# Moving the Toeplitz block loads of a depthwise convolution from SyncE's DMA queue to ScalarE's

## The diff under test

The function that loads a tw block takes the engine that issues as an argument and has no wait of its own any more. The first four blocks are still issued by SyncE. The others are issued by ScalarE, right after the instruction that evicts the second fill of the block whose slot is reused; that eviction has already waited for the matmuls of that fill. SyncE's step no longer has tw loads or their waits. Slots, sizes and bytes are as before.

```diff
@@ a_fill
             a.activation(agg_out[:, DB % 2, at:at + 3, :].rearrange("p s n -> p (s n)"), p_dw[:, 0:3 * PR],
                          ACT.Copy).then_inc(dw_ev, 1)
+            if F % SB_FILLS == SB_FILLS - 1 and F // SB_FILLS + TW_SLOTS < 2 * FILLS // SB_FILLS:
+                load_tw(a, F // SB_FILLS + TW_SLOTS)
@@
-        def sp_load_tw(sp, SB):
+        def load_tw(eng, SB):
             sb_ = SB % (FILLS // SB_FILLS)
-            wait(sp, dw_mm, SB_FILLS * (SB + 1 - TW_SLOTS))
             for i in range(2):
                 for p0, p1 in ((0, S - 1), (S - 1, S)):
-                    sp.dma_start(tw[S * i + p0:S * i + p1, SB % TW_SLOTS, i, :, :],
-                                 ins["w_toep"][p0:p1, SB_CH * sb_:SB_CH * sb_ + SB_CH, :]).then_inc(tw_in[SB % TW_SLOTS], 16)
+                    eng.dma_start(tw[S * i + p0:S * i + p1, SB % TW_SLOTS, i, :, :],
+                                  ins["w_toep"][p0:p1, SB_CH * sb_:SB_CH * sb_ + SB_CH, :]).then_inc(tw_in[SB % TW_SLOTS], 16)
@@ sp_step
             for F in fills.get(g, ()):
-                if F % SB_FILLS == 0 and F // SB_FILLS + TW_SLOTS - 1 < 2 * FILLS // SB_FILLS and F > 0:
-                    sp_load_tw(sp, F // SB_FILLS + TW_SLOTS - 1)
                 QB = F // QB_FILLS + 1
@@ sync program
             for SB in range(TW_SLOTS):
-                sp_load_tw(sp, SB)
+                load_tw(sp, SB)
```

## What the kernel has to compute

```python
qkv = conv1x1(gn(x), w_qkv)                      # 768 channels
agg = conv1x1_grouped(conv5x5_depthwise(qkv, w_dw), w_pw)   # 48 groups of 16
qkv = concatenate([qkv, agg], axis=1)            # 96 heads
q, k, v = split(qkv); q = relu(q); k = relu(k); v = append(v, ones)
vk  = einsum('bhds,bhes->bhde', v, k)
out = einsum('bhde,bhes->bhds', vk, q)
out = out[:, :, :-1] / (out[:, :, -1:] + 1e-15)
y   = batchnorm(conv1x1(out, w_proj))
```

## Baseline

| | |
|---|---|
| Time, median of 3 runs | 1951.59 us (1949.77 to 1953.18) |
| Profiled execution: its time, its span | 1959.19 us, 1957.4 us |
| Busy of the span: PE / DVE / ACT / POOL | 88% / 65% / 50% / 16% |
| Fills (PE L427) | x3072 matmuls, 192.9 us busy, from 474.9 to 1233.1 us |
| Eviction of p_dw (ACT L695) | x256, 106.4 us, mean 416 ns |
| tw loads | 256 DMAs of 110.2 KB and 256 of 2.3 KB, on SyncE |
| Queue q1 (SyncE's) / q10 (ScalarE's) | 225.95 MB / 38.54 MB |

### One profiled run, no edit

One profiled execution on the slowest core, in us unless ns is written; L12 is line 12 of the kernel. 1 busy time (PEld: TensorE's weight loads), 2 busy tenths in 40 slices (PEclk: granted clock), 3 DMA queues, 4 the chain that ended last, 5 costly groups with the idle time before them and its releaser, 6 DMA issues. The chain is left out here.

```text
span 1957.4 us, 43415 instructions
## 1 busy us (share of the span) xinstructions
PE 1714.9 (88%) x16396; PEld 1143.8 (58%) x16396; DVE 1275.5 (65%) x2887; ACT 975.2 (50%) x2581; POOL 308.9 (16%) x269
## 2 busy tenths in 40 slices
PE   1699999999999999999877888998998459999998
PEld 1355555555655555556655666666666236667666
DVE  4577777777556555644234344777777669999995
ACT  0254544454545444545333444545445127777776
POOL 1000000001111111100211211000000025555553
PEclk9899999999999999999888999999999659999999
DMA  3112222226557576647989888546543131211201
GB/s 107 42 67 83 83 83 83 83 83 182 176 184 208 165 219 195 198 143 184 256 213 263 239 251 258 158 118 165 135 122 110 52 123 45 89 67 67 80 39 50
DMA packets 208812, 267.53 MB, mean 137 GB/s; under 512 B 110872, under 2 KB 162208, under 8 KB 208608
## 3 DMA queue, kind: packets, MB, share of 16 engines
q1 hardware_dynamic: 198208, 225.95, 39.9%
q10 hardware_dynamic: 10240, 38.54, 6.2%
q0 software_dynamic: 160, 0.26, 0.0%
HBM read 149.11 MB, written 115.61 MB: 135 GB/s over the span
## 5 line engine op out<-in xcount | busy, mean ns | idle before, releaser
L500 DVE TENSOR_TENSOR vk<-p_vk,mask_vo 128x512 f32<-128x512 f32 x256 | 176.4, 689 | 459.7 <-PE p_vk L393 459.6
L835 POOL COPY q<-qd 98x768 f32<-98x768 f32 x128 | 110.1, 897 | 1060.8 <-DMA qd<-qkv_scratch 821.9
L427 PE MATMUL p_dw<-tw,q 98*64 98x98 f32 x3072 | 192.9, 261 | 73.3 <-ACT agg_out L695 40.9
L668 ACT ACTIVATE half_b<-p_qkv 98x384 f32<-98x384 f32 x256 | 134.0, 523 | 242.2 <-PE p_qkv L352 231.5
L695 ACT ACTIVATE agg_out<-p_dw 128x294 f32<-128x294 f32 x256 | 106.4, 416 | 240.7 <-PE p_dw L427 216.4
L427 PEld LDWEIGHTS p_dw<-tw,q 98*64 98x64 f32 x3072 | 143.7, 139 | 136.5 <-issue 54.4
L453 PE MATMUL p_g<-o,w_proj 128*128 128x392 f32 x512 | 203.9, 523 | 3.4 <-DVE var L556 2.9
L352 PE MATMUL p_qkv<-w_qkv,half_a 128*98 128x384 f32 x512 | 194.6, 504 | 6.7 <-DVE half_a L572 6.7
L352 PE MATMUL p_qkv<-w_qkv,z_odd 128*98 128x384 f32 x512 | 191.0, 496 | 1.8 <-DVE z_odd L572 1.8
L405 PE MATMUL p_out<-vk,qr 128*49 128x136 f32 x2048 | 169.7, 286 | 8.5 <-DVE oN L515 5.8
L712 ACT ACTIVATE o<-p_turn 128x196 f32<-128x196 f32 x256 | 85.2, 333 | 166.5 <-PE p_turn L414 165.2
(11 more groups left out here) (212 smaller groups left out, 3166.8 us busy)
## 6 DMA issues: line engine op xcount, KB each, us to landing
qkv_scratch<-half_b SPq DMA_DIRECT2D x32, 1176.0 KB
qd<-qkv_scratch SPq DMA_DIRECT2D x64, 588.0 KB
agg_scratch<-agg_out ACTq DMA_DIRECT2D x128, 294.0 KB, 5.6
tw<-in_w_toep SPq DMA_DIRECT2D x256, 110.2 KB
half_a<-agg_scratch SPq DMA_DIRECT2D x48, 392.0 KB, 6.5
half_b<-agg_scratch SPq DMA_DIRECT2D x48, 392.0 KB, 6.7
half_a<-in_x SPq DMA_DIRECT2D x16, 784.0 KB, 4.6
x_scratch<-xb SPq DMA_DIRECT2D x16, 784.0 KB, 4.2
```

The source lines that it names most:

```text
L427: mm = pe.matmul(p_dw[NP * cp:NP * cp + NP, PR * s:PR * s + PR], q2[:, U % Q2, DB_CH * cp + 3 * (f % DB_FILLS) + s, :, :].rearrange("r w q ...
L500: v.tensor_tensor(dst[:, :, 0:128].rearrange("p k (c n) -> p k c n", c=HC), src[:, :, 0:2 * D].unsqueeze(2).to_broadcast([128, 4, HC, 2 * D]),
L668: a.activation(raw[:, e, g % 4, :, r], p_qkv[r][0:PR, 0:QKV], ACT.Copy).then_inc(raw_ev, 1)
L835: g.tensor_copy(q2[:, U % Q2, DB_CH * cp:DB_CH * cp + DB_CH, :, :].rearrange("r n w q -> r w n q"), qd[:, :, at:at + DB_CH, :]).then_inc(q ...
```

## Measured

New time over old: 1.017, so slower.

The changed kernel takes 1987.67 us (median of 4 runs, 1984.68 to 1994.97), against 1952.38 us for the kernel before beside it: a ratio of 1.017, 95% interval 1.0145 to 1.0195. It is slower by about 35 us. The prediction was 1941 us, with a range that ended at 1975.

The account below looks back on a forecast made before the run. The prediction took TensorE to set the pace where the change acts. It summed 1951.6 - 30 (waits and lower clock) + 15 (second pass) + 3 (first pass), about 1940 us; predicted 1941 us, range 1920 to 1975.

Parts of the forecast that it names:

- TensorE sets the pace, and the second pass is the one that is thinly fed: Second pass, 912 to 1233 us: TensorE sets the pace; Toeplitz loads queue behind qd loads on SyncE, so it waits.
- The 20 us of waits for the Toeplitz blocks go: Second pass: TensorE's five waits for tw, 20.0 us in all, at most 6.2 us, vanish once tw leaves SyncE's queue.
- Another 10 us come back, since TensorE no longer resumes at the lower clock: Second pass: after each of five tw waits TensorE runs at the lower clock; estimated 2 us each, 10 us removed.
- A block costs ScalarE 0.9 to 1.3 us: ScalarE, each of 124 blocks: four added load issues take about 0.9 to 1.3 us of its time.
- Most of that fits into slack; TensorE pays 0.25 us for a block in the second pass, 15 us, and 3 us in the first: ScalarE's 112.9 us of p_dw waits absorb most; TensorE pays 0.25 us for each of 62 second-pass blocks, 3 us in first.
- The strongest way to the other side: Steps with three fills: ScalarE paces, each block costs TensorE 0.6 us, about 1977 us; slower by over 0.2% given 0.32.

## Looking back

### Why the prediction was wrong

The main cause of the 35 us: each block of Toeplitz loads makes ScalarE issue four DMAs of some 0.32 us each, in a row, between the evictions that TensorE waits for. Adding only such issues to the kernel before, with small loads into an unused tile and the Toeplitz loads left with SyncE, took the time from 1954.5 to 1984.9 us. Halving the issues at equal bytes and rows left 1969.3 us.

In what follows, a fill is one group of twelve matmuls (L427) into the single PSUM bank p_dw; the first pass is the 128 fills up to about 912 us in the kernel before, the second pass the 128 from there to 1233 us. The prediction took off 30 us for the second pass and added 15 us for ScalarE's issues there and 3 us in the first pass, about 1940 us. Of the 47 us by which it missed, 30 are the gain that did not come and some 16 the first pass, which lost 18.5 us and not 3.

- **TensorE sets the pace, and the second pass is the one that is thinly fed.** Right: before the change TensorE was idle for 54 of 321 us in the second pass, and for 21 of the 442 us before it. But the little idle time of the first pass was read as room, and there every late eviction came on top.
- **The 20 us of waits for the Toeplitz blocks go.** They went, but the gain did not come. TensorE's waits for the eviction of p_dw in that pass rose from 22.2 to 42.3 us, and its idle time stayed at 54 and 53 us. Nor did the waits need the move to go away: with only spare issues added to ScalarE, and SyncE loading as before, they fell to 0.8 us by themselves, probably because the fills came later. This is the first step that failed.
- **Another 10 us come back, since TensorE no longer resumes at the lower clock.** Wrong in sign. The mean granted clock of the second pass fell from 0.92 to 0.88 of full speed, and its matmuls took 285 instead of 267 us. TensorE spent more of the pass at the lower of its two levels, 1.2 GHz and not 2.4. Five waits of 20.0 us in all had been exchanged for 24 more waits for the eviction of p_dw (48 against 24). That these held the clock down is not shown: a kernel with the same issues, in which SyncE only kept its waits, had 0.91 and yet lost 16 us in the pass. No kernel with issues added to ScalarE had a clock above 0.92 there.
- **A block costs ScalarE 0.9 to 1.3 us.** Too low, though not by much: four issues took 1.33 us in the median of the 124 blocks, but 1.62 us on average; 20 blocks took over 2 us, the longest 4.3.
- **Most of that fits into slack; TensorE pays 0.25 us for a block in the second pass, 15 us, and 3 us in the first.** The 15 us were near the mark, though the 0.25 us was worked out from nothing: with nothing gained, the second pass lost 17 us. With ScalarE's loads in the second pass alone the kernel was 17.6 us slower than before. The 3 us are the term that was mis-sized; the first pass lost 18.5 us, about 0.3 us for each of its blocks, as much as in the second. The 112.9 us that ScalarE waited for TensorE in the second pass were counted as slack, and fell only to 89.4: not all of them stood where the issues came. Behind a block come the eviction of o (L714), whose bank TensorE's next transpose needs, the two stores of every fourth fill, and then the evictions of the next step. In the first pass TensorE's waits for the eviction of o rose from 0.5 to 7.7 us and those for p_dw from 18.7 to 26.0, together nearly the whole growth of its idle time.
- **The strongest way to the other side: ScalarE becomes the pacing engine when a block and a store come together, about 1977 us.** This is what happened, as to place. ScalarE as a whole stayed half idle (49% busy), so it was not its load. With the same issues moved to the end of its step, directly ahead of the stores and often eight in a row, ScalarE did nothing else for 3.44 us at a time and more, and the kernel took 2053.6 us. With the four split into two pairs behind two evictions it took 1974.6 us. The price hangs on how long a stretch the issues form and what stands behind it; the runs do not part these two.

The bytes played no part that these runs can tell. The Trainium skill says, in "DMA: Bandwidth & Descriptors", section "Issuing engines are not separate DMA queues", that issuing from several engines saves only the time it takes a sequencer to start a DMA. The traces fit that, without testing it alone: with the blocks in ScalarE's queue the DMA engines moved 227 GB/s in the second pass, against 240 before. Here that starting time was moved from SyncE, where only other DMAs stood behind it, to the engine that has TensorE waiting.

One thing stays open. How much the second pass would gain if the blocks left SyncE's queue and nobody paid for their issue was not tried. What is shown is that beside a late ScalarE it is worth nothing. The clock and the waits of each kernel come from one profile, so a few microseconds between two of them say nothing.

### What to carry to other kernels

An engine that is half idle (ScalarE was 50% busy here) need not have room for DMA issues; only the places between its instructions can have it. An engine that is nearly always busy, as TensorE was in the first pass, has no room to take a late eviction either. Before moving issues to an engine that empties PSUM for TensorE, take the time of a whole stretch of them from the trace (issues that are already there behind it included) and hold it against the slack of the very next eviction, not against the sum of the engine's waits. If they must go there, use few and large DMAs, and keep them apart from each other.

### What the runs showed of the hardware that was not expected

- The time of such a load's issue did not depend on its bytes: loads of 48 rows of 196 bytes and one of 196 bytes took ScalarE 318 ns in the median, loads of 48 rows of 2,352 bytes and one of 2,352 bytes 317 ns. A single load of 49 rows took 314 ns, so that two in place of four cost half. The stores of 64 rows of 4,704 bytes took 490 ns in the median (before the change).
- Some issues take several times longer, and why is open: the same load took up to 1.7 us in the changed kernel, and a store up to 2.2 us in the kernel before, where nothing else was issued on ScalarE in these passes. Two stores took 1.77 us in one place right behind four loads, and 1.11 us in another such place.
- Equal idle time did not mean equal speed. TensorE was idle for 54 and 53 us in the second pass, but its mean granted clock was 0.92 in one profile and 0.88 in the other, 267 and 285 us of busy time for the same matmuls. In another kernel with the same issues on ScalarE it was 0.91, with 276 us busy and 60 us idle.
